# Operations of an attention pipe at other units, and a score bank given to the turned probabilities

## What was changed

Scores get two banks (2 and 3) instead of three, and turned probabilities three (0, 1 and 6) instead of two, with the waits that go with it. Query projections, turns, the key and value projection, the router weights and two output tiles are hung on other units. Both halves of one query projection (second image, pair 0) are split in the same unit instead of in two. VectorE's four additions of the cross product's result stand one unit earlier, the first of them ahead of the loop.

```diff
--- before.py
+++ after.py
@@ -79,7 +79,7 @@
         bank = [top.enter_context(nc.psum_tensor(f"bank{i}", [P, 512], F32)) for i in range(8)]
         TURN = bank[0:2]
         X1, ACC = bank[2:4], bank[4:8]
-        SIM, HEAD_OUT = bank[2:4] + bank[6:7], bank[4:6]
+        SIM, PROB_TURN, HEAD_OUT = bank[2:4], bank[0:2] + bank[6:7], bank[4:6]
 
         K_BANK, V_BANK = (bank[0], bank[7]), (bank[1], bank[7])
         Q_BANK = ((bank[2], bank[4], bank[5], bank[7]), (bank[5], bank[7], bank[4], bank[7]))
@@ -331,9 +331,10 @@
             return (xT_hi[:, p, 0:S], xT_lo[:, p, 0:S]) if b == 0 else (q_o[:, p, 0, :], q_o[:, p, 1, :])
 
         ADD_AT, B_STAT_AT, B_SCALE_AT = 0, 1, 8
-        Q_AT = ({1: 2, 2: 5, 3: 10}, {0: 28, 1: 34, 2: 36, 3: 39})
-        B_TURN_AT, KV_AT, V_TURN_AT, X_BIAS_AT, RW_AT = (14, 16, 19, 21), 25, 30, 24, 35
-        Y_AT, Z_TURN_AT, C_NORM_AT = (45, 47, 52, 53), (57, 61, 62, 66), 66
+        Q_AT = ({1: 2, 2: 5, 3: 13}, {0: 28, 1: 35, 2: 36, 3: 41})
+        AT_ONCE = (1, 0)
+        B_TURN_AT, KV_AT, V_TURN_AT, X_BIAS_AT, RW_AT = (15, 17, 20, 22), 26, 31, 24, 38
+        Y_AT, Z_TURN_AT, C_NORM_AT = (45, 46, 50, 52), (57, 61, 62, 66), 66
         LOGIT_AT = PIPE - 2
 
 
@@ -352,6 +353,12 @@
 
         def q_at(v):
             return [(b, p) for b in range(B) for p in Q_AT[b] if Q_AT[b][p] == v]
+
+        def halves_at(b, p, r):
+
+            if (b, p) == AT_ONCE:
+                return (0, 1) if r == 0 else ()
+            return (r,)
 
         def group(n, g):
 
@@ -798,13 +805,13 @@
                     act.wait_ge(prob_turned, w + 1)
                     if h >= 2:
                         act.wait_ge(pv_done, h - 1)
-                    nc.scalar.activation(probT_hi[:, h % 2, :, tile_cols(i)], quarters(TURN[w % 2]),
+                    nc.scalar.activation(probT_hi[:, h % 2, :, tile_cols(i)], quarters(PROB_TURN[w % 3]),
                                          ACT.Copy).then_inc(probT_hi_done, 1)
                 if v < ALL:
                     act.wait_ge(max_done, v + 1)
                     if v >= SLOTS:
                         act.wait_ge(prob_turned, v - SLOTS + 1)
-                    nc.scalar.activation(prob[:, v % SLOTS, :], SIM[v % 3][:, :], ACT.Exp,
+                    nc.scalar.activation(prob[:, v % SLOTS, :], SIM[v % 2][:, :], ACT.Exp,
                                          bias=neg_max[:, v:v + 1], accum_out=row_sum[:, v:v + 1]).then_inc(exp_done, 1)
                 t = tile_at(v, B_SCALE_AT + 1, 1)
                 if t is not None:
@@ -815,7 +822,7 @@
                                          scale=rstd["b"][:, TB + t:TB + t + 1]).then_inc(b_scaled, 1)
                 for r in range(2):
                     for b, p in q_at(v - r):
-                        q_hi(b, p, (r,))
+                        q_hi(b, p, halves_at(b, p, r))
                 t = tile_of(v, B_TURN_AT)
                 if t is not None:
                     xT_hi_tile("b", TB + t, B_TURN)
@@ -1099,18 +1106,21 @@
                     V.scalar_tensor_tensor(q_o[other, p, r, :], Q_BANK[b][p][own, :], SCALE, f32(q_o[own, p, r, :]),
                                            ALU.mult, ALU.subtract).then_inc(proj_lo_done, 1)
 
+            def cross_add(t):
+                xt = x_res[:, TB + t, :]
+                V.tensor_tensor(xt, ACC[t][:, :], xt, ALU.add).then_inc(cross_added, 1)
+
             k_lo(0)
             q_lo(0, 0)
+            dve.wait_ge(cross_done, B * NC)
+            cross_add(ADD_ORDER[0])
             v_lo(0)
 
             def b_behind(u):
 
-                t = tile_at(u, ADD_AT, 1)
-                if t is not None:
-                    if t == 0:
-                        dve.wait_ge(cross_done, B * NC)
-                    xt = x_res[:, TB + ADD_ORDER[t], :]
-                    V.tensor_tensor(xt, ACC[ADD_ORDER[t]][:, :], xt, ALU.add).then_inc(cross_added, 1)
+                t = tile_at(u + 1, ADD_AT, 1)
+                if t is not None and t >= 1:
+                    cross_add(ADD_ORDER[t])
                 t = tile_at(u, B_STAT_AT, 1)
                 if t is not None:
                     dve.wait_ge(cross_added, TB + t + 1)
@@ -1148,7 +1158,7 @@
             for v in range(PIPE):
                 if v < ALL:
                     dve.wait_ge(sim_done, v + 1)
-                    V.tensor_reduce(neg_max[:, v:v + 1], SIM[v % 3][:, :], AX_X, ALU.max, negate=True).then_inc(max_done, 1)
+                    V.tensor_reduce(neg_max[:, v:v + 1], SIM[v % 2][:, :], AX_X, ALU.max, negate=True).then_inc(max_done, 1)
                 if 0 <= v - 1 < ALL:
                     dve.wait_ge(exp_done, v)
                     V.reciprocal(row_inv[:, v - 1:v], row_sum[:, v - 1:v]).then_inc(inv_done, 1)
@@ -1156,13 +1166,13 @@
                     w = v - SPLIT_LAG
                     i, h = w % TB, w // TB
                     dve.wait_ge(probT_hi_done, w + 1)
-                    V.tensor_tensor(probT_lo[:, h % 2, :, tile_cols(i)], quarters(TURN[w % 2]),
+                    V.tensor_tensor(probT_lo[:, h % 2, :, tile_cols(i)], quarters(PROB_TURN[w % 3]),
                                     f32(probT_hi[:, h % 2, :, tile_cols(i)]), ALU.subtract).then_inc(probT_lo_done, 1)
                 b_behind(v)
                 c_behind(v)
                 for r in range(2):
                     for b, p in q_at(v - 1 - r):
-                        q_lo(b, p, (r,))
+                        q_lo(b, p, halves_at(b, p, r))
                 t = tile_of(v - 1, B_TURN_AT)
                 if t is not None:
                     xT_lo_tile("b", TB + t, B_TURN)
@@ -1530,21 +1540,22 @@
                 if 0 <= v - TURN_LAG < ALL:
                     w = v - TURN_LAG
                     pe.wait_ge(prob_done, w + 1)
-                    if w >= 2:
-                        pe.wait_ge(probT_lo_done, w - 1)
-                    turn(TURN[w % 2], prob[:, w % SLOTS, :]).then_inc(prob_turned, 1)
+                    if w == 1:
+                        pe.wait_ge(v_lo_done, 1)
+                    if w == 2:
+                        pe.wait_ge(cross_added, TB + 1)
+                    if w >= 3:
+                        pe.wait_ge(probT_lo_done, w - 2)
+                    turn(PROB_TURN[w % 3], prob[:, w % SLOTS, :]).then_inc(prob_turned, 1)
                 if v < ALL:
                     b, h, i = v // UNITS, v % UNITS // TB, v % TB
                     if v % (2 * TB) == 0:
                         pe.wait_ge(proj_lo_done, LOS * b + split_to(h // 2))
-                    if v == 2:
-                        pe.wait_ge(cross_added, TB + 1)
-                        pe.wait_ge(v_lo_done, 1)
-                    if v >= 3:
-                        pe.wait_ge(exp_done, v - 2)
+                    if v >= 2:
+                        pe.wait_ge(exp_done, v - 1)
                     q = q_o[:, h // 2, h % 2, tile_cols(i)]
-                    nc.tensor.matmul(SIM[v % 3][:, :], q, kT_lo[b], start=True, stop=False)
-                    nc.tensor.matmul(SIM[v % 3][:, :], q, kT_hi[b], start=False, stop=True).then_inc(sim_done, 1)
+                    nc.tensor.matmul(SIM[v % 2][:, :], q, kT_lo[b], start=True, stop=False)
+                    nc.tensor.matmul(SIM[v % 2][:, :], q, kT_hi[b], start=False, stop=True).then_inc(sim_done, 1)
                 if v >= OUT_LAG:
                     h, j = (v - OUT_LAG) // TB, (v - OUT_LAG) % TB
                     n = h // 2
```

## What the kernel has to compute

```python
x = x + xattn(layernorm(x), ctx)          # gelu(x ctx^T) * (x ctx^T), times ctx
# attention, of the normalised x
q, k, v = xn @ Wq, (xn @ Wkv)[..., :64], (xn @ Wkv)[..., 64:]
sim = einsum('bhid,bjd->bhij', q * SCALE, k)
out = einsum('bhij,bjd->bhid', softmax(sim), v)
x = x + layernorm(out @ Wo, out_norm_w, out_norm_b)
x = x + experts(layernorm(x))             # top 2 of 8, silu(gate) * up, down
```

## Where the time went without the edit

| what | value |
|---|---|
| median of 3 runs | 1342.28 us (1342.13 to 1342.41) |
| the profiled execution's own time | 1338.36 us |
| its span, first to last instruction | 1336.5 us |
| PE (TensorE) busy | 1308.2 us, 98% |
| DVE (VectorE) busy | 863.0 us, 65% |
| ACT (ScalarE) busy | 684.1 us, 51% |
| POOL (GpSimd) busy | 405.2 us, 30% |
| mean granted TensorE clock | 0.997 of full speed |
| PE busy from 720 to 870 us, the pipe | 136.66 of 150 us |

### One profiled run, no edit

How to read it: one execution, slowest core, us unless ns; L and a number is a source line. 1 busy time by engine, 2 the same in 40 slices (tenths; PEclk the granted TensorE clock), 3 DMA queues, 4 the chain that set the end, 5 groups by cost and what they waited for, 6 DMA issues and landing times.

```text
span 1336.5 us, 18207 instructions
## 1 busy us (share of the span) xinstructions
PE 1308.2 (98%) x6085; PEld 1078.6 (81%) x6085; DVE 863.0 (65%) x1165; ACT 684.1 (51%) x951; POOL 405.2 (30%) x343
## 2 busy tenths in 40 slices
PE   8999999999999999999999899999999999999997
PEld 6888888888888888888887677787888888888886
DVE  6644444444485444444445776867999999999994
ACT  3333333333344333333334775744887787787783
POOL 2222222222254222222222763637322222211211
PEclk9999999999999999999999999999999999999999
DMA  7232222222222222222220002033445831466300
GB/s 279 76 125 96 94 94 94 94 94 94 95 95 95 94 94 94 94 99 102 104 72 0 1 1 95 12 132 118 143 133 194 308 111 32 150 213 218 92 9 1
DMA packets 51066, 138.40 MB, mean 104 GB/s; under 512 B 5440, under 2 KB 5952, under 8 KB 51008
## 3 DMA queue, kind: packets, MB, share of 16 engines
q1 hardware_dynamic: 45776, 127.17, 26.7%
q0 software_dynamic: 5232, 10.50, 3.9%
HBM read 223.63 MB, written 10.22 MB: 175 GB/s over the span
## 4 chain that ended last, share of the span: by engine, by line
PE 92%; DVE 4%; ACT 2%; issue 1%; DMA 0%; POOL 0%; POOLq 0%; SPq 0%; ACTq 0%
PE bank L1367 29%; PE bank L1369 28%; PE bank L1368 28%; PE bank L1375 4%; PE bank L1397 1%; DVE probT_lo L1159 1%; DVE activated L1151 1%; PE bank L1546 1%; PE bank L1547 1%; ACT probT_hi L801 0%; ACT prob L807 0%; DVE q_o L1099 0%; DMA x_res<-in_x 0%; DVE gu_lo L1081 0%; PE bank L1525 0%
## 5 line engine op out<-in xcount | busy, mean ns | idle before, releaser
L480 POOL TENSOR_TENSOR ctxN_lo<-ctxN_raw,ctxN_hi 128x512 fp32r<-128x512 f32 x128 | 165.3, 1291 | 501.6 <-DVE ctxN_hi L980 501.6
L986 DVE TENSOR_TENSOR hid<-bank,activated 128x512 f32<-128x512 f32 x128 | 88.4, 691 | 275.1 <-ACT activated L691 275.1
L691 ACT ACTIVATE activated<-bank 128x512 f32<-128x512 f32 x128 | 76.6, 598 | 359.1 <-PE bank L1369 357.5
L1367 PE MATMUL bank<-ctxN_hi,hidT_lo 128*128 128x512 f32 x512 | 199.4, 389 | 0.1
L1369 PE MATMUL bank<-ctxN_hi,hidT_hi 128*128 128x512 f32 x512 | 199.2, 389 | 0.0
L1368 PE MATMUL bank<-ctxN_lo,hidT_hi 128*128 128x512 f32 x512 | 199.2, 389 | 0.0
L1367 PE MATMUL bank<-xT_hi,ctxT_lo 128*128 128x512 f32 x508 | 198.1, 390 | 0.0
L1369 PE MATMUL bank<-xT_hi,ctxT_hi 128*128 128x512 f32 x508 | 197.7, 389 | 0.0
L1368 PE MATMUL bank<-xT_lo,ctxT_hi 128*128 128x512 f32 x508 | 197.6, 389 | 0.0
L1081 DVE TENSOR_TENSOR gu_lo<-raw,gu_hi 128x2048 fp32r<-128x2048 f32 x69 | 156.4, 2293 | 10.0 <-ACT gu_hi L754 5.9
L1367 PE MATMUL bank<-gu_hi,xT_lo 128*128 128x512 f32 x376 | 149.0, 396 | 1.3 <-DVE gu_lo L1081 0.5
(11 more groups left out here) (253 smaller groups left out, 2413.9 us busy)
## 6 DMA issues: line engine op xcount, KB each, us to landing
raw<-in_gate_up SPq DMA_DIRECT2D x69, 1024.0 KB
ctxT_raw<-in_ctx_turned SPq DMA_DIRECT2D x64, 512.0 KB, 3.7
ctxN_raw<-in_ctx_rows SPq DMA_DIRECT2D x64, 512.0 KB, 4.5
wo_raw<-in_gate_up SPq DMA_DIRECT2D x23, 1024.0 KB
xn<-in_down SPq DMA_DIRECT2D x23, 1024.0 KB
x_res<-in_down SPq DMA_DIRECT2D x23, 1024.0 KB
out_x<-x_res SPq DMA_DIRECT2D x8, 256.0 KB, 2.5
xn_rows<-xn SPq DMA_DIRECT2D x8, 256.0 KB, 2.5
```

What stands on the lines that cost most here:

```text
L480: nc.gpsimd.tensor_tensor(ctxN_lo[:, k % 2, :], ctxN_raw[:, (k // 2) % 2, k % 2, :], f32(ctxN_hi[:, k % 2, :]), ALU.subtract).then_inc(ctx ...
L691: nc.scalar.activation(activated[:, k % 2, :], X1[k % 2][:, :], ACT.Gelu_apprx_tanh).then_inc(gelu_done, 1)
L986: V.tensor_tensor(hid[:, k % 2, :], X1[k % 2][:, :], activated[:, k % 2, :], ALU.mult).then_inc(hid_done, 1)
L1367: nc.tensor.matmul(out_ap, l_lo, r_hi, start=start and i == 0, stop=False)
```

## Expected

TensorE was taken as the limit, but not full, in the attention pipe from 720 to 870 us. New waits of 8.9 us less gains of 6.5 us made it about 2.4 us slower: 1344.7 us, between 1337 and 1351.

## On the chip

The kernel now needs 0.88% more time.

The kernel became slower: 1352.88 us median of 6 runs (1349.86 to 1354.47) against 1342.2 us, the median of 6 runs of the kernel before. The medians differ by 10.7 us; the ratio of the runs is 1.0088, with a 95% interval of 1.0074 to 1.0103, so about 11.8 us. The profiled execution took 1354.47 us with a span of 1352.5 us. The loss stands in the pipe: from its first scores to its last the traces show 159.3 us, against 144.6 us before, and from there to the end 473.4 against 472.0 us.

A forecast was written before the change was run, and what follows sets the result against it.

The forecast's parts named there:

- The hold by the product: Attention pipe, first tile of each head: ScalarE's copy waits for an older head's output product, delaying exponential and scores; 8.9 us lost.
- the seven units: Units 21, 25, 29, 33, 37, 49 and 53, behind which no moved operation covers the new wait: 7 x 1.2 = 8.4 us.
- three more: Three further units of the pipe, behind which turned tiles cover part of the new wait: another 0.5 us lost.
- The gain of 3 us from the third bank for turned probabilities: In the pipe, turns wait for the low part three units back instead of two: 3 of 6.3 us of waits won.
- the ten holds: New score waits in the pipe behind seven uncovered units, 8.4 us, and three partly covered ones, 0.5 us: 8.9 us lost.
- the forecast without the holds: The pipe's gains alone: 3 us from the third bank for turned probabilities and 3.5 us from moved operations, together 6.5 us.
- The net of the banks: In the pipe, 8.9 us lost with two score banks, less 3 us won by the third bank for turned probabilities.
- The moved operations: Query projection behind unit 13 and both halves at once shorten waits for normalised tiles (2.9 us) and queries (1.7 us); 3.5 won.

## Review

### Why the direction was forecast and the size was not

**The main cause.** Two score banks make the scores of unit `v` wait for the exponential of `v - 2`. In ScalarE's program order that exponential stands behind a copy of turned probabilities that needs TensorE's next unit (`v - 1`): the turn there, and at a head's first tile an output product too. So TensorE waited for an exponential that waited for TensorE, 26 times for 19.0 us, where the kernel before had no such wait. Copy and low part put one unit later (the product kept 10 units behind the scores), with the two score banks kept, brought the ratio to the kernel before from 1.0088 to 0.9985, 13.8 us, as much as the banks cost at these units (about 14 us, below). The turn alone is not what costs: the exponential needs the same turn in any case, since it writes one of four slots of probabilities, and with the copy one unit later it waited for that turn for 23.9 us in all without a loss of time. The product's part of the 13.8 us is 4.8 us, measured with the product alone one unit earlier; the rest, which lies with the places of copy and low part, was not split further. With three score banks the scores need the exponential of `v - 3`, and the tie is one unit slack.

**The hold by the product: right, and for the seven units also in size.** The forecast was that at a head's first tile an older head's output product holds the copy, and so the scores behind. It named seven units with a hold of 1.2 us, 8.4 us, and put 0.5 us on three more, 8.9 us in all. The scores behind exactly those seven show 0.98 us of recorded wait, 1.22 us by the spacing of units (2.82 instead of 1.60 us). Against the kernel with the operations at their new units but the old banks the seven take 8.3 us longer and the three 1.9 us, 10.28 us together. With the product one unit earlier the ten waits went; the ratio fell to 1.0052, 4.8 us. That is less than 10.28 us, in part because the earlier product met a new wait of 2.1 us of its own. The same step in the kernel before, with three score banks, gave 0.9993 (0.9978 to 1.0008).

**The gain of 3 us from the third bank for turned probabilities, with nothing but the ten holds set against it: the step that failed.** The turns' waits for the low part did go, from 6.3 us to none in the list, but no gain was left. With the product early, and so without the ten holds, the changed kernel was still 7.0 us slower than the kernel before (ratio 1.0052); the forecast without the holds is 6.5 us faster. It counted the waits that a bank removes, and of those that the other bank adds only the ten holds: these are 8.5 of the 19.0 us of waits for the exponential, and the other 16 waits, 10.5 us, it put at nothing. Some of them stand just where the turns had waited. With the new units and the old banks the turns of units 8, 9 and 10 waited 0.6, 0.7 and 1.0 us for VectorE's low part; in the changed kernel the scores right behind these turns wait 0.9, 0.9 and 1.0 us for the exponential. Units 2 and 5, where no turn had waited, wait 2.1 us more. Units 1 to 10 take 4.7 us longer than with the new units and the old banks, of which 1.6 us are the low clock's at unit 3 (4.90 us, against 3.30 us at the full clock with the product early). The chain of waits of the kernel after shows another such wait, at unit 31. It begins at a held copy, but its wait of 1.02 us is no hold by the product, since with the product early it was still 1.04 us:

```profile
788.13 0.61 ACT probT_hi L808
...
788.76 0.69 DVE probT_lo L1169
789.46 0.59 DVE kT_lo L1094
...
790.07 0.68 DVE kT_lo L1094
...
790.79 0.70 DVE activated L1161
...
792.35 0.50 PE bank L1557
```

From the copy to these scores this takes 4.2 us: copy, low part, two operations that happen to hang there, maximum, exponential. In this chain every operation that VectorE has to do between the low part and the maximum is in the path of the scores. With copy and low part one unit later no wait was recorded at unit 31.

**The net of the banks was mis-sized.** The forecast for both banks together was 8.9 less 3, or 5.9 us. At the new units they measured 1.0088 / 0.9984 = 1.0104 (the changed kernel over the one with the old banks), about 14 us, and at the old units 15.9 us (ratio 1.0119, 1.0102 to 1.0136). What a third bank for turned probabilities is worth beside three score banks wasn't tried, as all eight banks are in use; so the 3 us by themselves are not measured, only that the net had no room for them.

**The moved operations: right in mechanism, less in size.** The forecast for the operations hung on other units was a gain of 3.5 us. With the old banks they give 2.1 us (ratio 0.9984, 0.9974 to 0.9993), and two kinds of wait fell as told: for normalised tiles from 2.9 us to none, for queries from 1.7 to 0.7 us. Part of that came back as waits for the low part (6.3 to 7.4 us).

So the forecast of 2.4 us slower had the sign and the hold, but counted as a gain what the missing score bank turned into other waits; 11.8 us were measured, 1352.88 us, outside the range of 1337 to 1351 us.

What the Trainium skill says on the page "PSUM — Partial Sum Buffer", section "Engine vs sequencer instructions", bears on this: the queues of ScalarE and VectorE are strictly first in, first out. The trace agrees: the exponential that started at 812.17 us had its maximum ready at 808.03 us, and the turn that it needs began at 809.82 us and takes about 0.6 us, yet it ran only behind the copy, which started at 811.67 us. The page "Perfetto Trace Analysis" of the Trainium skill, section "Optimization Strategy", says that the same gap repeated on the engine that should be full can mean too little SBUF or PSUM for the next tile. The seven gaps of 0.98 us agree; with copy and low part one unit later, and no bank more, these seven went too.

### What to carry to other kernels

Where engines work in program order, the number of buffers between two of them has to cover the whole way round: write down for each buffer which unit of each other engine must have ended before it is free, and which waits that engine has ahead of it in its own order. A wait that a moved buffer removes is a gain only if the engine that waited does not wait for the same late engine at its next step, so count both ends of the trade. If a buffer has to be given up, try first to put the operation that ties two engines (here the copy) one unit later, and be wary of putting it behind its partner (here the exponential) in the same unit: the first gave back 13.8 us in this kernel, the second cost some 40 us more.

### What the runs showed of the hardware

The six runs of the kernel after spread from 1349.86 us at a mean granted clock of 0.997 to 1354.47 us at 0.994, with the same instructions. In its profiled run the granted clock was 0.83 in the mean of 720 to 730 us and 0.66 from 910 to 920 us, so in part of each at the lower of the two levels (1.2 and 2.4 GHz); TensorE had been busy for 0.93 of the 2 us from 720 to 722 us, ahead of the first fall. In the kernel before the clock stayed at 1.00 there, with 1.04 of 2 us busy, and with the product one unit earlier in the changed kernel it stayed at 1.00 with 0.56 of 2 us busy. Why it fell in one and not in the others is open. At unit 3 of the pipe the low clock cost 1.6 us: 4.90 us, against 3.30 us at the full clock with the product early.
